# A graph attention stage whose weighing of the second 128 edges moves from VectorE to ScalarE and GpSimd

**Trace summary.** How to read it: one execution, slowest core, us unless ns; L and a number is a source line. 1 busy time by engine, 2 the same in 40 slices (tenths; PEclk the granted TensorE clock), 3 DMA queues, 4 the chain that set the end, 5 groups by cost and what they waited for, 6 DMA issues and landing times. The chain is left out here.

```text
span 708.0 us, 12367 instructions
## 1 busy us (share of the span) xinstructions
PE 636.0 (90%) x3662; PEld 531.9 (75%) x3662; DVE 534.4 (75%) x1389; ACT 490.7 (69%) x1005; POOL 273.7 (39%) x303
## 2 busy tenths in 40 slices
PE   7997949999979978989989999999957999979994
PEld 5874439989958866767769999887745677759894
DVE  4985866999646665878878888877757889847896
ACT  3875836877756657777876777666546999934666
POOL 5024238878514453344343333333325565300000
PEclk9998969999989998999999999999995999999998
DMA  5530011111000000000000000000000000000122
GB/s 150 163 99 30 0 46 46 46 44 30 2 1 1 0 1 1 0 0 0 0 1 1 1 1 0 1 1 0 1 0 0 3 5 4 12 12 31 47 74 90
DMA packets 32634, 16.76 MB, mean 24 GB/s; under 512 B 1948, under 2 KB 32584, under 8 KB 32584
## 3 DMA queue, kind: packets, MB, share of 16 engines
q1 hardware_dynamic: 31528, 15.63, 7.5%
q10 hardware_dynamic: 1056, 0.52, 0.2%
HBM read 11.69 MB, written 4.46 MB: 23 GB/s over the span
## 5 line engine op out<-in xcount | busy, mean ns | idle before, releaser
L1224 ACT ACTIVATE G<-pG,lstm_b 128x512 f32<-128x512 f32 (+1 forms) x252 | 155.7, 635 | 67.1 <-PE pG L1213 56.7
L1213 PE MATMUL pG<-H_hi,WT_hi 128*128 128x512 f32 (+2 forms) x252 | 96.2, 382 | 14.9 <-POOL H_lo L1285 9.1
L1213 PE MATMUL pG<-H_hi,WT_lo 128*128 128x512 f32 (+2 forms) x252 | 95.6, 379 | 0.0
L1213 PE MATMUL pG<-H_lo,WT_hi 128*128 128x512 f32 (+2 forms) x252 | 95.4, 379 | 0.0
L1285 POOL TENSOR_TENSOR H_lo<-G,H_hi 128x512 f32 (+2 forms) x36 | 49.5, 1374 | 91.1 <-DVE H_hi L1254 91.1
L1288 POOL TENSOR_TENSOR S_lo<-G,S_hi 128x512 fp32r<-128x512 f32 (+1 forms) x36 | 45.5, 1263 | 80.8 <-DVE S_hi L1256 80.8
L1213 PEld LDWEIGHTS pG<-H_hi,WT_hi 128*128 128x128 f32 x252 | 48.4, 192 | 26.0 <-issue 13.1
L1251 DVE TENSOR_TENSOR G<-G 128x512 f32<-128x512 f32 (+1 forms) x72 | 45.1, 626 | 20.0 <-ACT G L1230 19.4
L132 DVE BATCH_NORM_STATS2 n_st<-z 128x6 f32<-128x128 f32 x256 | 55.8, 281 | 2.2
L1213 PEld LDWEIGHTS pG<-H_hi,WT_lo 128*128 128x128 f32 x252 | 48.4, 192 | 8.5
L1213 PEld LDWEIGHTS pG<-H_lo,WT_hi 128*128 128x128 f32 x252 | 48.4, 192 | 7.7
(11 more groups left out here) (234 smaller groups left out, 1696.1 us busy)
## 6 DMA issues: line engine op xcount, KB each, us to landing
xs_c<-in_x_dram SPq DMA_DIRECT2D x16, 256.0 KB, 2.8
out_dram<-os_ SPq DMA_DIRECT2D x16, 256.0 KB, 2.3
xs_a<-in_x_dram SPq DMA_DIRECT2D x14, 256.0 KB, 3.3
Wn<-in_L_gnn_Wih_dram SPq DMA_DIRECT2D x4, 256.0 KB, 3.1
Wn<-in_L_gnn_Whh_dram SPq DMA_DIRECT2D x3, 256.0 KB, 3.0
xs_a<-in_x_dram ACTq DMA_DIRECT2D x2, 256.0 KB, 3.9
score_rows<-sT SPq DMA_DIRECT2D x16, 16.0 KB, 1.4
eT<-score_rows SPq DMA_DIRECT2D x2, 128.0 KB, 2.0
```

The costliest lines, as they stand in the source:

```text
L1213: ins = pe.matmul(cols(pG[ts.slot][g], ts), w, h, start=(i == 0), stop=(i == len(parts) - 1))
L1224: act.activation(cols(G[:, ts.slot, g, :], ts), cols(pG[ts.slot][g], ts), ACT.Tanh if g == G_ else ACT.Sigmoid, bias=lstm_b[:, 4 * ts.pi + ...
```

**Timings so far.**

- time, median of 3: 707.72 us (707.5 to 709.29)
- the profiled execution: 709.75 us, span 708.0 us
- TensorE busy (matmul): 636.0 us, 90%
- VectorE busy: 534.4 us, 75%
- ScalarE busy: 490.7 us, 69%
- GpSimd busy: 273.7 us, 39%
- mean granted TensorE clock: 0.955

**Task.**

```python
def _L3_gnn_ref(H, W_lin, W_val, a, W_out, A0, src, dst):
    ...                               # bt 64, n 128 nodes, d 128, 4 heads of 32, 256 edges
    ex = jnp.exp(e_t - m[src])
    denom = jax.ops.segment_sum(ex, src, num_segments=n)
    attn = ex / denom[src]
    Vt = Xv[:, dst].transpose(1, 0, 2, 3)
    Y = jax.ops.segment_sum(attn[..., None] * Vt, src, num_segments=n)
    Y = Y.transpose(1, 0, 2, 3).reshape(bt, n, d)
    return Y @ W_out.T
...
x = _layernorm(x + _L3_gnn_ref(x, ...), axis=-1)
```

**Patch.** The second 128 edges (c = 1) take another way: ScalarE copies pVg of c = 1 from PSUM to a new SBUF buffer vg (fetch_v, first in its list of a step), and GpSimd multiplies vg with the weights into pr. VectorE weighs only c = 0. The semaphore pr_done is split in two. In ScalarE's list, copy_y now stands behind apply3. GpSimd's pipeline is straight code for all tiles.

```diff
--- before.py
+++ after.py
@@ -1493,6 +1493,7 @@
                 pr = sc.sb("pr", [P, 2, EC, TB, P])
                 yT = sc.sb("yT_h", [P, 2, TB, P])
                 z3 = sc.sb("z3", [P, 2, TB, P])
+                vg = sc.sb("vg", [P, 2, TC])
                 os_ = sc.sb("os_", [P, 2, TB, P])
                 n3 = Norm(sc, "n3", eps[:, 0:1])
                 pVg = [[sc.ps(f"pVg{i}{c}") for c in range(EC)] for i in range(2)]
@@ -1500,22 +1501,38 @@
                 pZ = sc.ps("pZ")
                 soft = Softmax(1, soft_buf, *soft_tables)
                 soft_before = Softmax(0, soft_buf, *soft_tables)
-                vg_ps, pr_done, y_ps, y_sb, o_ps, z_done, o_done = (
-                    sc.sem(n) for n in ("vg_ps", "pr_done", "y_ps", "y_sb", "o_ps", "z_done_h", "o_done"))
+                vg_ps, vg_sb, pr0_done, pr1_done, y_ps, y_sb, o_ps, z_done, o_done = (
+                    sc.sem(n) for n in ("vg_ps", "vg_sb", "pr0_done", "pr1_done", "y_ps", "y_sb", "o_ps", "z_done_h", "o_done"))
                 o_out = [sc.sem(f"o_out{i}") for i in range(2)]
                 with nc.Block() as block:
+                    @block.gpsimd
+                    def _(pool):
+                        def weigh(t, s, j, at):
+                            if t == 0:
+                                pool.wait_ge(soft_buf.chain, 3)
+                            if t == NT // 2:
+                                pool.wait_ge(soft_buf.chain, 6)
+                            pool.wait_ge(vg_sb, t + 1)
+                            if late(t):
+                                pool.wait_ge(y_ps, t - 1)
+                            pool.tensor_tensor(pr[:, s, 1, :, :].rearrange("p b (h d) -> p (b h) d", h=HEADS),
+                                               vg[:, s, :].rearrange("p (r d) -> p r d", d=HD),
+                                               att[:, 1, ds(t * BH, BH)].unsqueeze(2).broadcast_to([P, BH, HD]), ALU.mult).then_inc(pr1_done, 1)
+                        pipeline(pool, NT, [(0, weigh)], straight=NT)
+
                     @block.tensor
                     def _(pe):
                         def gather(t, s, j, at):
                             for c in range(EC):
                                 if late(t):
-                                    pe.wait_ge(pr_done, EC * t + c - 3)
+                                    pe.wait_ge(vg_sb if c else pr0_done, t - 1)
                                 for i, part in enumerate((V_hi, V_lo)):
                                     ins = pe.matmul(pVg[s][c][:, :], dstT[:, P * c:P * c + P], part[:, ds(t * TB, TB), :], start=(i == 0), stop=(i == 1))
                                 ins.then_inc(vg_ps, 1)
 
                         def combine(t, s, j, at):
-                            pe.wait_ge(pr_done, EC * t + EC)
+                            pe.wait_ge(pr0_done, t + 1)
+                            pe.wait_ge(pr1_done, t + 1)
                             if late(t):
                                 pe.wait_ge(y_sb, t - 1)
                             for b in range(TB):
@@ -1537,6 +1554,12 @@
 
                     @block.scalar
                     def _(act):
+                        def fetch_v(t, s, j, at):
+                            act.wait_ge(vg_ps, EC * t + EC)
+                            if late(t):
+                                act.wait_ge(pr1_done, t - 1)
+                            act.copy(vg[:, s, :], pVg[s][1][:, :]).then_inc(vg_sb, 1)
+
                         def copy_y(t, s, j, at):
                             act.wait_ge(y_ps, t + 1)
                             if late(t):
@@ -1550,18 +1573,17 @@
                             if late(t):
                                 act.wait_ge(o_out[s], 16 * j)
                             n3.apply_act(act, z3[:, s, :, :], os_[:, s, :, :], t, s, o_done)
-                        pipeline(act, NT, [(1, copy_y), (3, apply3), (2, root), (0, at_tiles({4: lambda: soft.exp(act)}))], straight=8)
+                        pipeline(act, NT, [(0, fetch_v), (3, apply3), (1, copy_y), (2, root), (0, at_tiles({4: lambda: soft.exp(act)}))], straight=8)
 
                     @block.vector
                     def _(dve):
                         def weigh(t, s, j, at):
-                            for c in range(EC):
-                                dve.wait_ge(vg_ps, EC * t + c + 1)
-                                if late(t):
-                                    dve.wait_ge(y_ps, t - 1)
-                                dve.tensor_tensor(pr[:, s, c, :, :].rearrange("p b (h d) -> p (b h) d", h=HEADS),
-                                                  pVg[s][c][:, :].rearrange("p (r d) -> p r d", d=HD),
-                                                  att[:, c, ds(t * BH, BH)].unsqueeze(2).broadcast_to([P, BH, HD]), ALU.mult).then_inc(pr_done, 1)
+                            dve.wait_ge(vg_ps, EC * t + 1)
+                            if late(t):
+                                dve.wait_ge(y_ps, t - 1)
+                            dve.tensor_tensor(pr[:, s, 0, :, :].rearrange("p b (h d) -> p (b h) d", h=HEADS),
+                                              pVg[s][0][:, :].rearrange("p (r d) -> p r d", d=HD),
+                                              att[:, 0, ds(t * BH, BH)].unsqueeze(2).broadcast_to([P, BH, HD]), ALU.mult).then_inc(pr0_done, 1)
 
                         def stats3(t, s, j, at):
                             dve.wait_ge(o_ps, t + 1)
```

**Effect.** New time over old: 1.0017, so close to no change.

| | before | after |
|---|---|---|
| time, median | 708.17 us (17 runs, 706.59 to 709.54) | 709.53 us (17 runs, 708.18 to 710.94) |
| the profiled execution, and its span | 709.75 us, 708.0 us | 708.18 us, 706.2 us |

The ratio is 1.0017, with a 95% interval of 1.0009 to 1.0025: about 1.2 us slower, clear of noise, and within 0.3%.

The account below looks back on a forecast made before the run. The prediction took TensorE, at 3.61 us a tile, to bound the stage from the second tile on. Loop +0.4, wait behind the division +0.1 and last tile +0.3 summed to +0.8 us; it expected 708.5 us, range 706.8 to 711.2.

Parts of the forecast that it names:

- TensorE bounds the stage, so the gain is at most some 1 to 1.5 us: From the second tile on, TensorE's 3.61 us a tile limits gains to 1 to 1.5 of 2.8 us waited for weighing.
- A cycle over two tiles of 7.31 us against 7.22, +0.05 us a tile: In the loop, pY, pZ, z to root, copy, product and hand-overs take 7.31 us; TensorE's two tiles take 7.22.
- Eight tiles of the loop cost +0.4 us: Eight loop tiles each lose 0.05 us to the cycle over two tiles, +0.4 us together.
- Tile 6 late by 0.9 us, absorbed; +0.1 at the wait behind the division: Around the exponential, tile 6 comes 0.9 us late; the division wait, ended 0.68 us earlier, absorbs most, leaving +0.1.
- At the last tile +0.3 us: At the last tile the second half's longer way shows once, costing +0.3 us.
- The strongest way to the other side, a product of 1.8 us: GpSimd's product takes 1.8 us, the cycle 7.7; 14 tiles at 0.24 give +3.4, 711.1 us; chance of slower 0.30.

**Why the prediction was right, and where its terms were off.**

The forecast was 708.5 us, within 0.3%, with +0.8 us as its sum. The changed kernel took 709.53 us, inside the range, at a ratio of 1.0017 (1.0009 to 1.0025), about +1.2 us.

That the sum came so near is in part luck, for its terms were off in opposite ways. By the traces, counted from the first division, the part up to tile 7 came out at -0.6 us where +0.1 was forecast, tiles 8 to 15 at +1.9 where +0.4 and +0.3 were, and the drain (from the last pY to the end) at -0.2 where nothing was. The 1 to 1.5 us that might be gained stood in the text, but not in the sum.

The main cause of the measured outcome: taking a weighing off VectorE does save time, but the second half's new way through ScalarE and GpSimd comes too late for TensorE, and costs more than was saved. In the trace of the kernel with only the copy of pY put back, GpSimd's product ends at 668.45 us and TensorE's pY starts at 668.55, after idling. With GpSimd's product cut to a quarter (0.40 us instead of 1.05, three of four batch entries left out) and ScalarE's copy of pY put back in its old place, the kernel took 706.84 us, ratio 0.9972. From the first division to the end that is 72.4 us, against 74.4 before and 75.5 changed: 2.0 us saved, 3.1 us lost again. Of the 3.1 the full product brings back 2.7 us even with the old order (75.1), and the new order adds 0.4. The shorter product also frees VectorE's shift, so the 2.7 us are those of the late product and of that hold together.

**"TensorE bounds the stage, so the gain is at most some 1 to 1.5 us."** Right in kind, but too low: 2.0 us were had with both delays gone. Tiles stayed at 3.61 or 3.62 us wherever nothing was late. The gain was read from TensorE's waits for the weighing alone. It left out that a pair of short ways lets the first tile start 0.6 us earlier (3.00 instead of 3.60 us behind the start of the first division, with the quarter product), and that the last tile's pY, which has no gather ahead of it, could come 2.86 us behind its forerunner instead of 3.33.

**"A cycle over two tiles of 7.31 us against 7.22, +0.05 us a tile."** The mechanism was shown. With the product done twice the starts of pY went from 3.75 to 4.19 us apart in the mean, 0.43 us a tile where 1.12 was added, somewhat under half as a cycle over two tiles with a little slack has it. A walk through the cycle in the changed kernel's trace, from pY at 670.82 to pY at 678.08, took 7.26 us. Two of its terms were off and nearly made up for each other: the product took 1.05 us and not 1.4, and the stretch from the start of pY to the start of z took 3.1 us (670.82 to 673.90), not 2.68, of which the 0.3 us for hand-overs covers a part.

**"Eight tiles of the loop cost +0.4 us."** This is the term that was mis-sized: from tile 7 to tile 15 it measured +1.91 us, of which 0.18 fall on the last tile. The pace of a steady cycle was taken for all tiles. But a cycle that is as long as TensorE's own pace has no slack to take up a delay, and the delays come at four tiles: behind the division (4.34 and 4.03 us) and at the next turn of the loop (3.81 and 4.05), while the other tiles up to the last but one took 3.62 to 3.64. With the product cut to a quarter, which gives the cycle slack, three of the four fell to between 3.60 and 3.64 us; the first, 4.35, stayed until the order was put back too (3.71).

**Left out: the turned order on ScalarE.** The diff also put the copy of pY behind the scaling of the output tile, and the forecast gave this no price. By itself, with both halves still on VectorE, it made the kernel slower at a ratio of 1.0019, with matmuls of pZ waiting for the copy 2.5 us. In the changed kernel, however, putting it back gave only 0.4 us by the traces, and the times do not tell it from nothing (ratio 1.0015 instead of 1.0017): the product became what TensorE waited for. The two delays lie side by side, and the order's is mostly hidden behind the product's. With the product cut short the same order was worth 1.7 us.

**Left out: GpSimd's product holds up VectorE's shift.** The shift n_sh, a 128x4 operation, took 0.92 us instead of 0.16 when it started inside GpSimd's product, and ended with it (666.68 and 666.66 us). The trace of before had it already, in an earlier layer: a shift of 1.15 us from 134.35, beside a GpSimd operation of 1.27 us from 134.21. With the shift ahead of the weighing it never met the product, all sixteen took 0.16 us, and the kernel gained 0.6 us by the traces (ratio 1.001 instead of 1.0017, with overlapping intervals). How much of that is the hold, and how much that the shift simply comes sooner, stays open. The Trainium skill has this rule in "SBUF — State Buffer", in the section on the two separate sides of SBUF: a VectorE operation with two SBUF inputs and a GpSimd operation that reads SBUF take one shared port pair in turns, each for a whole instruction. By that rule a shift that starts inside the product can't end before it; the trace agrees (0.02 us after it).

**"Tile 6 late by 0.9 us, absorbed; +0.1 at the wait behind the division."** Half right. Tile 6 was later by 0.1 us than before, counted from the first division, not 0.9. At tile 7 the changed kernel was ahead by 0.6 us, about the 0.69 us of the weighing that VectorE no longer did behind the division.

**"At the last tile +0.3 us."** Right in kind: that step took 3.51 us instead of 3.33. The drain behind it became 0.2 us shorter, which the forecast had not counted.

**The strongest way to the other side, a product of 1.8 us.** It did not come: a broadcast operand beside a busy VectorE left the product at 1.05 us.

**What to carry to other kernels.**

When work is moved from a busy engine to a detour over two others, compute the whole cycle that closes through it and compare it with the bounding engine's pace over as many tiles. If the two are equal, the steady tiles will look untouched, but a one-off delay (here a division and a turn of a loop) is no longer absorbed. If two delays end at nearly the same time, undoing one can show next to nothing (0.4 us here, where it was worth 1.7 with the other gone); undo both before one of them is called harmless, and read the order of an in-order engine's list in the diff as a change in its own right.

**What the runs showed of the hardware.**

- GpSimd's product with a broadcast operand took 1.05 us for 128x512 and 0.40 us for 128x128, less than its 128x512 subtraction in the same kernel (1.285 us, for a result that is rounded to another type).
- A VectorE operation of 0.16 us with two SBUF operands took up to 0.95 us when GpSimd's product was running, while the weighing, which reads PSUM and SBUF, stayed at 0.69 us at the first tile, where it ran beside the product. The other way round, one product took 1.43 us instead of 1.05 when it started inside VectorE's scan of 1.42 us (in the kernel with the product done twice).
- At the second turn of the loop of the changed kernel, ScalarE's and VectorE's first instructions (at 680.1 us) came after 0.2 and 0.5 us of idling for which the profile shows no releaser. GpSimd's product of that tile then ended at 681.79, and pY started at 681.89.
